# VectorE's order in two attention layers: the output's sum and statistics behind the first rotation, the input's low part ahead of the scores' subtractions

## The chip, the core and the metric

The kernel runs on one core of a Trainium2 chip. The metric is the device time of one execution in microseconds; the time before is 1267.22 us, the median of three runs from 1266.98 to 1267.90. The core has a matrix engine (TensorE, PE in the profile; its weight loads are PEld), a vector engine (VectorE, DVE), an activation engine (ScalarE, ACT), a general engine (GpSimd, POOL) and a queue that starts transfers (SyncE, SP). Each works through its own list of instructions in order and waits for the others by semaphores.

## The reference

The input has 16 batches of 256 tokens and 128 channels. A first block (gated convolution, attention within chunks of 64 keys, normalisation) is not touched by the change. Behind it come two layers, and one more normalisation. Of one layer:

```python
h = shift_token(x)                       # second half of the channels, one token back
q, k, v = split(h @ wqkv)                # 8 heads of 64
q, k = l2norm(q) * qs, l2norm(k) * ksc
q, k = rotary_xpos(q, k)                 # x * cos * scale + rotate_half(x) * sin * scale
o = local_attention(q, k, v)             # windows of 64 queries, 128 keys, softmax
x = x + o @ wo
h = layernorm(shift_token(x)) * lg + lb
a, g = split(h @ w1 + b1)
x = x + (a * gelu(g)) @ w2 + b2
```

After the second layer the result is `layernorm(x + layers(x))`, over the channels of each token.

## The kernel before

A batch is a unit; it has two tiles of 128 tokens. Both layers run as one pipeline of 32 units: two units make one turn, a turn has four steps, one per tile. In a step each engine works on several units at once: the attention of the present tile, the queries, keys and values of the unit ahead, and the second half (projection, normalisation, MLP) of units behind. `F_LATE` says how many steps behind: the statistics of the normalisation come 4 steps late, the products of the MLP 7, the output's sum 8, the last normalisation 9. The order on each engine is that in which `body` writes its calls, so it is fixed by hand; there is no scheduler.

On VectorE a step of the old order is: the maximum of the scores (L1313, two instructions), their subtraction (L1317, two), in tile 1 the input's low part (L1262) and the last chunk of the MLP's products (L1212), in the second layer the second residual (L1234), the normalised input (L1204), in tile 0 the output's sum (L1243, and in the second layer its statistics, L1195 and L1199), the first rotation (L1179, L1180, with the norms' sums L1182), the residual sum (L1277), the guard of the norm (L1190), the sum of the exponentials and its inverse (L1295, L1299), in tile 1 the other two products of the MLP (L1212), in tile 0 the statistics (L1195, L1199), and the second rotation with its guard. Tile 0 and tile 1 take turns.

Around it: GpSimd adds and scales what a rotation made (L713, L722, L725) and scales part of the weights (L763). ScalarE squares the queries and keys (L916), rounds the transposed input (L921), copies transposed weights (L1003) and transposed queries and keys (L937), and makes the exponentials (L1008; a table load stands ahead of it where the activation of the MLP went before). TensorE makes, in a step, the scores (L1592 and L1600), a transpose, a first query-key product, the transposed weights (L1614), the attention's output (L1639), a second query-key product (L1522), transposes of queries and keys (L1527), the weighted values (L1628), in tile 1 the value half of the hidden projection, a second transpose, the values' product, and last `down` (L1561), the MLP's output; the gate half of the hidden projection (L1540) is in tile 0.

The input enters the query-key products in two parts, a rounded one (L921) and the rest, the low part, which VectorE takes as transposed input minus rounded input. The second query-key product of tile 1 writes the bank in which the transposed input stood, so it waits for the low part (`f_read["hT"]`). `down` waits for all three products of the MLP (`u_done`). The scores wait for the last subtraction of the step before (`f_sub`).

Of the kernel before, what the change touches and what calls it, by code (L numbers as in the profile page):

```python
# [60 lines left out]
def wait(engine, sem, value):  # L61

    if isinstance(value, int) and value <= 0:
        return
    engine.wait_ge(sem, value)
# [107 lines left out]
def build(nc, t):  # L173

    ctx = ExitStack()
    with ctx:
        def sb(name, shape, dt=FP32):
            return ctx.enter_context(nc.sbuf_tensor(name, shape, dt))
# [109 lines left out]
        yo = [sb(f"yo{p}", [P, TILES, DIM]) for p in range(PAIR)]  # L288
# [82 lines left out]
        def f_steps(turn):  # L371

            for s in range(F_STEPS):
                yield (s, *divmod(s, TILES))
# [8 lines left out]
        def f_exists(turn, s, lag=0):  # L383

            if turn in ("first", "second"):
                return F_STEPS * (turn == "second") + s >= lag
            return turn not in ("drain", "drain2") or F_STEPS * (turn == "drain2") + s < lag
# [33 lines left out]
        def prepares(turn, p, ahead=1):  # L421

            return turn not in ("drain", "drain2") and not (turn == "last" and p + ahead >= PAIR)
# [612 lines left out]
        def _(dve):  # L1036
# [129 lines left out]
            def layers_program():  # L1166
# [18 lines left out]
                def guard(index, before, m):  # L1185

                    at = slice(F_HEADS * m, F_HEADS * (m + 1))
                    dve.wait_ge(norm_summed, index + 1)
                    wait(dve, rnorm_set, 4 * before + m + 1)
                    nc.vector.tensor_reduce(norm2[:, at], norm_floor[:, at, :], AX.X, ALU.max).then_inc(guarded, 1)  # L1190
# [45 lines left out]
                def finished(it, local, layer):  # L1236

                    par, unit, turn_of = local % PAIR, PAIR * it + local, local // PAIR
                    b, last_layer = unit - BATCH * layer, layer == LAYERS - 1
                    dve.wait_ge(f_made["down"], unit + 1)  # L1240
                    dve.wait_ge(resb_set if last_layer else mid_kept, b + 1)
                    wait(dve, m_out[par], 16 * (it + turn_of))
                    nc.vector.tensor_tensor(yo[par][:, :, :], f_bank("down", local, "middle")[:, 0:TILES * DIM].rearrange("p (t d) -> p t d", t=TILES),  # L1243
                                            resb[par][:, :, :], ALU.add).then_inc(f_read["down"], 1)
                    if last_layer:
                        dve.wait_ge(f_read["down"], unit + 1)
                        stats(yo[par], zstat[par], zmv[par], z_bn, z_stats, b)
# [11 lines left out]
                def low_part(it, local, turn):  # L1259

                    dve.wait_ge(hT_rounded, PAIR * it + local + 1)
                    nc.vector.tensor_tensor(fhT_low[local % PAIR][:, :], f_bank("hT", local, turn)[:, 0:SEQ],  # L1262
                                            fhT_high[local % PAIR][:, :].bitcast(FP32), ALU.subtract).then_inc(f_read["hT"], 1)
# [37 lines left out]
                def body(it, turn, layer_of):  # L1301
                    for s, p, tile in f_steps(turn):
                        n, unit = F_STEPS * it + s, PAIR * it + p

                        def late(kind):
                            return f_late(turn, s, kind)

                        if f_exists(turn, s):
                            e, m = fE[s % F_RING], fmx[s % 2]
                            both = [banks[k][:, :].rearrange("p (a k) -> p a k", a=4) for k in range(2)]  # L1310
                            dve.wait_ge(f_scored, n + 1)
                            for k in range(2):
                                nc.vector.tensor_reduce(m[:, k, :], both[k], AX.X, ALU.max).then_inc(f_max, 1)  # L1313
                            wait(dve, eT_made, 2 * (n - F_RING) + 2)
                            for k in range(2):
                                dve.wait_ge(f_max, 2 * n + k + 1)
                                ins = nc.vector.tensor_tensor(e[:, k, :, :], both[k], m[:, k, :].unsqueeze(2).broadcast_to([P, 4, F_KEYS]), ALU.subtract)  # L1317
                            ins.then_inc(f_sub, 1)
                        if tile == 1 and prepares(turn, p, 2):
                            low_part(it, p + 2, turn)  # L1320
                        if late("values") is not None:
                            mixed(it, late("values"), layer_of(late("values")))
                        if late("residual") is not None and layer_of(late("residual")) == LAYERS - 1:
                            both_residuals(it, late("residual"), LAYERS - 1)
                        if late("norm") is not None:
                            normalised(late("norm") % PAIR, PAIR * it + late("norm"))
                        if late("yo") is not None:
                            finished(it, late("yo"), layer_of(late("yo")))
                        if prepares(turn, p):
                            at = 2 * tile  # L1330
                            rotate(4 * (unit + 1) + at, 4 * (p + 1) + at, at, turn, layer_of(p + 1))
                        if f_exists(turn, s, F_XO_LAG):
                            attended(it, s, layer_of)
                        if prepares(turn, p):
                            guard(4 * (unit + 1) + 2 * tile, unit, 2 * tile)
                        if f_exists(turn, s):
                            exponentials_summed(n, s)
                        if late("z") is not None and layer_of(late("z")) == LAYERS - 1:
                            closed(it, late("z"))
                        if late("values") is not None:  # L1340
                            valued(it, late("values"), layer_of(late("values")))
                        if late("stats") is not None:
                            local = late("stats")
                            par = local % PAIR
                            dve.wait_ge(mn_in[par], 80 * (it + local // PAIR + 1))
                            stats(mn[par], mstat[par], mmv[par], m_bn, m_stats, PAIR * it + local)
                        if prepares(turn, p):
                            at = 2 * tile + 1
                            rotate(4 * (unit + 1) + at, 4 * (p + 1) + at, at, turn, layer_of(p + 1))
                            guard(4 * (unit + 1) + at, unit, at)  # L1350
# [392 lines left out]
```

## Time and profile before

| | |
|---|---|
| median of three runs | 1267.22 us |
| profiled execution | 1270.72 us |
| its span | 1268.9 us |
| PE busy | 1173.3 us (92%) |
| DVE busy | 1123.5 us (89%) |
| ACT busy | 945.6 us (75%) |
| POOL busy | 1022.9 us (81%) |

The profile is one execution, and its times are counted from the start of the span, which lies within the profiled execution's own time. The two layers run from about 560 us to the end. A timeline row gives the start and the length of an instruction, its engine and line, what it writes and reads, and in brackets how long the engine stood idle ahead of it and what it then got from whom. Names of buffers stand without their numbers, and a buffer that is used again keeps its first name: `wqkv` and `probs` hold transposed keys and queries in the layers, `qT` a rotation's result. PEclk is the granted clock of TensorE as a share of full speed. Some matmuls are missing from the trace, and an engine at work on several instructions at once starts the next before the row of the last ends.

### The profile page before, as it was taken

How to read it: one execution, taken by the hardware profiler on the slowest of the kernel's cores; microseconds unless marked ns; L12 is line 12 of the kernel's file. 1: busy time of each engine (PE TensorE's matmuls, PEld its weight loads, DVE VectorE, ACT ScalarE, POOL GpSimd, SP SyncE). 2: the span in 40 equal slices, each digit the busy share in tenths (PEclk: the TensorE clock that was granted, in tenths of full speed). 3: DMA queues.
4: the chain of work that ended last, by engine and by line, in shares of the span. 5: the costliest groups of instructions: out<-in, count | busy, mean ns of one | idle time of the engine just before them, and what ended most of it. 6: DMA issues, size and time to landing. Idle time of an engine off the chain costs nothing.

```text
span 1268.9 us, 36857 instructions
## 1 busy us (share of the span) xinstructions
PE 1173.3 (92%) x12416; PEld 980.3 (77%) x12416; DVE 1123.5 (89%) x2084; ACT 945.6 (75%) x1755; POOL 1022.9 (81%) x1285
## 2 busy tenths in 40 slices
PE   5899999999999999878899999999999898989975
PEld 4688888888888888766678788787877777777764
DVE  3899999999999999949989999999999999999963
ACT  3677777777777777746788888888888787787851
POOL 1688877777777777788999999999998989898941
PEclk8999999999999999989999999999999999999987
DMA  5100000000000000002122121112222221112110
GB/s 140 54 14 14 15 14 12 12 12 12 12 12 12 12 8 10 14 10 52 43 46 52 41 49 43 44 46 50 52 49 50 51 49 47 44 43 54 41 34 24
DMA packets 87053, 44.29 MB, mean 35 GB/s; under 512 B 43908, under 2 KB 80048, under 8 KB 86960
## 3 DMA queue, kind: packets, MB, share of 16 engines
q1 hardware_dynamic: 86960, 43.08, 13.6%
q8 instruction: 55, 0.90, 0.3%
q14 instruction: 38, 0.31, 0.1%
HBM read 19.99 MB, written 6.29 MB: 21 GB/s over the span
## 4 chain that ended last, share of the span: by engine, by line
PE 52%; DVE 25%; issue 12%; POOL 7%; ACT 2%; DVEq 1%; POOLq 0%; ACTq 0%
PE bank L1441 8%; PE bank L1422 8%; PE bank L1406 7%; PE bank L1561 4%; DVE f_sum L1295 4%; PE bank L1600 3%; PE bank L1380 3%; PE bank L1452 3%; PE bank L1540 3%; DVE qT L1180 3%; PE bank L1522 3%; DVE norm_floor L1182 2%; DVE uT L1212 2%; DVE qT L1179 2%; POOL probs L661 2%
## 5 line engine op out<-in xcount | busy, mean ns | idle before, releaser
L661 POOL TENSOR_TENSOR probs<-probs,coef 128x1024 f32<-128x1024 f32 x128 | 240.9, 1903 | 5.0
L722 POOL TENSOR_TENSOR rnorm<-norm,halves 128x8 f32<-128x8 f32 x128 | 211.3, 1651 | 0.0
L713 POOL TENSOR_TENSOR kT<-qT 128x512 f32<-128x512 f32 x128 | 163.5, 1277 | 39.5 <-DVE qT L1180 38.2
L1091 DVE TENSOR_REDUCE mx<-bank 128x16 f32<-128x1024 f32 x128 | 153.3, 1198 | 22.7 <-PE bank L1422 22.2
L1080 DVE TENSOR_REDUCE sums<-probs 128x16 f32<-128x1024 f32 x128 | 154.0, 1217 | 9.1 <-ACT probs L847 7.2
L847 ACT ACTIVATE probs<-probs 128x1024 f32<-128x1024 f32 x128 | 134.9, 1054 | 24.7 <-DVE probs L1097 21.9
L1097 DVE TENSOR_TENSOR probs<-bank,mx 128x1024 f32<-128x1024 f32 x128 | 149.8, 1212 | 0.0
L841 ACT ACTIVATE wT<-bank 128x512 f32<-128x512 f32 x256 | 138.3, 594 | 14.1 <-PE bank L1406 13.6
L725 POOL TENSOR_TENSOR kT<-kT,rnorm 128x512 f32<-128x512 f32 x128 | 133.6, 1044 | 10.0
L1406 PE MATMUL bank<-ident,probs 128*128 128x128 f32 x1024 | 136.9, 277 | 3.5 <-issue 2.9
L1422 PE MATMUL bank<-kT,qT 64*128 64x256 f32 x1024 | 130.2, 394 | 3.3 <-DVE probs L1097 3.0
L1441 PEld LDWEIGHTS bank<-wT,v 128*64 128x64 f32 x2048 | 111.3, 137 | 24.1 <-issue 16.3
L1441 PE MATMUL bank<-wT,v 128*64 128x128 f32 x2048 | 126.9, 277 | 1.8 <-DVE y L1113 1.3
L1406 PEld LDWEIGHTS bank<-ident,probs 128*128 128x128 f32 x1024 | 114.1, 142 | 18.5 <-issue 15.3
L1313 DVE TENSOR_REDUCE fmx<-bank 128x4 f32<-128x512 f32 x128 | 82.5, 686 | 39.0 <-PE bank L1600 38.7
L1422 PEld LDWEIGHTS bank<-kT,qT 64*128 64x128 f32 x1024 | 95.5, 190 | 27.0 <-issue 13.2
L1540 PE MATMUL bank<-hT,w 128*128 128x256 f32 (+1 forms) x384 | 98.4, 393 | 3.8 <-DVE uT L1212 2.3
L855 ACT ACTIVATE oT<-bank 128x256 f32<-128x256 f32 x128 | 47.3, 379 | 73.0 <-PE bank L1441 72.6
L1522 PE MATMUL bank<-wqkv_high,fhT_high 128*128 128x512 f32 x192 | 93.0, 484 | 7.3 <-DVE fhT_low L1262 5.4
L1179 DVE TENSOR_TENSOR qT<-bank,table 128x512 f32<-128x512 f32 x128 | 87.0, 680 | 1.8 <-ACT qT L916 1.5
L763 POOL TENSOR_TENSOR probs<-probs,f_rsum 128x640 f32<-128x640 f32 x64 | 80.4, 1256 | 8.2 <-DVE f_rsum L1299 8.2
L1180 DVE TENSOR_TENSOR qT<-bank,table 128x512 f32<-128x512 f32 x128 | 87.0, 680 | 0.0
(132 smaller groups left out, 3000.4 us busy)
## 6 DMA issues: line engine op xcount, KB each, us to landing
probs<-f_v SPq DMA_DIRECT2D x96, 128.0 KB, 2.3
res<-stage_x SPq DMA_DIRECT2D x48, 128.0 KB, 4.3
xn<-in_x SPq DMA_DIRECT2D x16, 128.0 KB, 2.1
xr<-in_x SPq DMA_DIRECT2D x16, 128.0 KB, 2.1
stage_x<-xo SPq DMA_DIRECT2D x32, 64.0 KB, 1.6
hn<-stage_x SPq DMA_DIRECT2D x32, 64.0 KB
mn<-mid SPq DMA_DIRECT2D x64, 32.0 KB
stage_x<-yo SPq DMA_DIRECT2D x16, 128.0 KB, 2.1
```

The source lines that it names most:

```text
L661: nc.gpsimd.tensor_tensor(out=e[:, :, :, :], in0=e[:, :, :, :], in1=coef[r % 2][:, 2, A_REP * at:A_REP * (at + 1), :].unsqueeze(3).broadca ...
L713: nc.gpsimd.tensor_tensor(out=qk[m][:, :, :], in0=on_self[m % 2][:, :, :], in1=on_partner[m % 2][:, :, :], op=ALU.add).then_inc(added, 1)
L722: nc.gpsimd.tensor_tensor(out=rnorm[:, at], in0=norm2[:, at], in1=halves[:, 0:F_HEADS], op=ALU.pow).then_inc(rnorm_set, 1)
L841: nc.scalar.activation(wT[2 * r + hp][:, :, :, :], banks[4 + hp][:, :], ACT.Copy).then_inc(wT_read, 1)
L847: nc.scalar.activation(e[:, :, :, :], e[:, :, :, :], ACT.Exp).then_inc(exp_done, 1)
L1080: nc.vector.tensor_reduce(sums[r][:, A_REP * at:A_REP * (at + 1), :], E[(s + at) % E_RING][:, :, :, :], AX.X, ALU.add).then_inc(sum_done, 1)
L1091: nc.vector.tensor_reduce(mx[s % 2][:, :, :], score_pair(s), AX.X, ALU.max).then_inc(max_set, 1)
L1097: nc.vector.tensor_tensor(E[s % E_RING][:, :, :, :], score_pair(s), mx[s % 2][:, :, :].unsqueeze(3).broadcast_to([P, A_REP, CHUNKS, CHUNK] ...
L1406: ins = nc.tensor.transpose(banks[4 + hp][:, P * (2 * kb + hh):P * (2 * kb + hh + 1)], e[:, 2 * hp + hh, 2 * kb:2 * kb + 2, :], ident[:, :])
L1422: ins = nc.tensor.matmul(banks[2 * half + a // 2][:, SEQ * (a % 2):SEQ * (a % 2 + 1)], qT[p][lo:lo + A_HD, A_REP * j + a, P * tile:P * (ti ...
L1441: ins = nc.tensor.matmul(bank[A_HD * hh:A_HD * (hh + 1), P * hp:P * (hp + 1)], v[ap][:, kb, A_HD * og:A_HD * (og + 1)], wT[2 * r + hp][:, ...
L1540: return nc.tensor.matmul(bank[0:rows, col:col + SEQ], w1[layer][:, at:at + rows], hT2[par][:, :], start=True, stop=True)
```

## The change

Two pieces of VectorE's step are written in another place; nothing else differs. The low part of tile 1 stands between the maximum and the subtractions instead of behind both, and the output's sum, with its statistics in the second layer, stands behind the first rotation, the residual sum and the guard instead of ahead of them.

```diff
                             for k in range(2):
                                 nc.vector.tensor_reduce(m[:, k, :], both[k], AX.X, ALU.max).then_inc(f_max, 1)
+                        if tile == 1 and prepares(turn, p, 2):
+                            low_part(it, p + 2, turn)
+                        if f_exists(turn, s):
                             wait(dve, eT_made, 2 * (n - F_RING) + 2)
                             for k in range(2):
                                 dve.wait_ge(f_max, 2 * n + k + 1)
                                 ins = nc.vector.tensor_tensor(e[:, k, :, :], both[k], m[:, k, :].unsqueeze(2).broadcast_to([P, 4, F_KEYS]), ALU.subtract)
                             ins.then_inc(f_sub, 1)
-                        if tile == 1 and prepares(turn, p, 2):
-                            low_part(it, p + 2, turn)
...
-                        if late("yo") is not None:
-                            finished(it, late("yo"), layer_of(late("yo")))
                         if prepares(turn, p):
                             at = 2 * tile
                             rotate(4 * (unit + 1) + at, 4 * (p + 1) + at, at, turn, layer_of(p + 1))
...
                         if prepares(turn, p):
                             guard(4 * (unit + 1) + 2 * tile, unit, 2 * tile)
+                        if late("yo") is not None:
+                            finished(it, late("yo"), layer_of(late("yo")))
                         if f_exists(turn, s):
                             exponentials_summed(n, s)
```

The new file has one line more from here on: the subtraction is L1320 there.

VectorE's row in tile 1 of a unit of the first layer before (`fmx` is the maximum, `probs<-bank,fmx` the subtraction, `fhT_low` the low part, `uT` the MLP's product, `hc` the normalised input):

```order
L1313 TENSOR_REDUCE fmx<-bank 128x4 x2
L1317 TENSOR_TENSOR probs<-bank,fmx 128x512 x2
L1262 TENSOR_TENSOR fhT_low<-bank,fhT_high 128x256
L1212 SCALAR_TENSOR_TENSOR uT<-bank,b_0,ge 85x256
L1204 SCALAR_TENSOR_TENSOR hc<-mn,mmv,mrstd 128x128 x2
L1179 TENSOR_TENSOR qT<-bank,table 128x512
```

and the same place now:

```order
L1313 TENSOR_REDUCE fmx<-bank 128x4 x2
L1262 TENSOR_TENSOR fhT_low<-bank,fhT_high 128x256
L1320 TENSOR_TENSOR probs<-bank,fmx 128x512 x2
L1212 SCALAR_TENSOR_TENSOR uT<-bank,b_0,ge 85x256
L1204 SCALAR_TENSOR_TENSOR hc<-mn,mmv,mrstd 128x128 x2
L1179 TENSOR_TENSOR qT<-bank,table 128x512
```

The low part has moved past the two subtractions; all that follows keeps its place.

VectorE's row in tile 0 of a unit of the second layer before (`yo` is the output's sum, `zstat` and `zmv` its statistics, `qT` and `norm_floor` the first rotation, `mid` the residual sum, `norm` the guard):

```order
L1317 TENSOR_TENSOR probs<-bank,fmx 128x512 x2
L1243 TENSOR_TENSOR yo<-bank,resb 128x256
L1195 BN_STATS zstat<-yo 128x6 x2
L1199 BN_AGGR zmv<-zstat 128x2 x2
L1179 TENSOR_TENSOR qT<-bank,table 128x512
L1180 TENSOR_TENSOR qT<-bank,table 128x512
L1182 TENSOR_REDUCE norm_floor<-qT 128x8
L1277 TENSOR_TENSOR mid<-bank,res 128x128
L1190 TENSOR_REDUCE norm<-norm_floor 128x8
L1295 TENSOR_REDUCE f_sum<-probs 128x8
```

and the same place now:

```order
L1320 TENSOR_TENSOR probs<-bank,fmx 128x512 x2
L1179 TENSOR_TENSOR qT<-bank,table 128x512
L1180 TENSOR_TENSOR qT<-bank,table 128x512
L1182 TENSOR_REDUCE norm_floor<-qT 128x8
L1277 TENSOR_TENSOR mid<-bank,res 128x128
L1190 TENSOR_REDUCE norm<-norm_floor 128x8
L1243 TENSOR_TENSOR yo<-bank,resb 128x256
L1195 BN_STATS zstat<-yo 128x6 x2
L1199 BN_AGGR zmv<-zstat 128x2 x2
L1295 TENSOR_REDUCE f_sum<-probs 128x8
```

The output's sum and its four statistics have moved past five instructions and stand just ahead of the sum of the exponentials.

## Rows read from the trace of the kernel before

**Rows 1.** Busy us by stretch: PE, PEld, DVE, ACT, POOL; then PEclk, DMA share, GB/s.

```profile
700.00:800.00 100.00, 97.44 (x1148) 80.05 (x1146) 92.64 (x203) 84.36 (x161) 93.49 (x81) 1.00 0.20 47
...
1100.00:1200.00 100.00, 91.81 (x1080) 74.63 (x1080) 92.62 (x221) 77.17 (x143) 90.35 (x84) 1.00 0.20 48
```

**Rows 2.** Waits from 620 to 920: us in total, times, longest.

```profile
PE bank L1561 <- DVE uT L1212: 6.3, 14, 0.5
```

**Rows 3.** Timeline, first layer, one unit: start us, length, instruction [idle before].

```profile
837.40 1.29 DVE L1313 TENSOR_REDUCE fmx<-bank 128x4 f32<-128x512 f32 x2 [0.23 <-PE bank L1600]
...
838.28 0.38 ACT L921 ACTIVATE fhT_high<-bank 128x256 fp32r<-128x256 f32 x1
838.61 1.28 DVE L1317 TENSOR_TENSOR probs<-bank,fmx 128x512 f32<-128x512 f32 x2
...
841.42 1.06 ACT L1008 ACTIVATE probs<-probs 128x1024 f32<-128x1024 f32 x1
...
843.11 1.20 DVE L1295 TENSOR_REDUCE f_sum<-probs 128x8 f32<-128x1024 f32 x1
...
844.47 0.85 DVE L1212 SCALAR_TENSOR_TENSOR uT<-bank,b,ge 128x256 f32<-128x256 f32 x2
...
845.38 1.60 PE L1561 MATMUL bank<-w,uT 128*128 128x128 f32 x12 [0.44 <-DVE uT L1212]
```

**Rows 4.** Timeline: the rounded copy and VectorE, stage's start and another unit.

```profile
567.73 0.36 ACT L921 ACTIVATE fhT_high<-bank 128x256 fp32r<-128x256 f32 x1
568.13 0.42 DVE L1262 TENSOR_TENSOR fhT_low<-bank,fhT_high 128x256 fp32r<-128x256 f32 x1 [7.74 <-ACT fhT_high L921]
...
777.82 0.38 ACT L921 ACTIVATE fhT_high<-bank 128x256 fp32r<-128x256 f32 x1
778.07 1.28 DVE L1317 TENSOR_TENSOR probs<-bank,fmx 128x512 f32<-128x512 f32 x2
```

**Rows 5.** Timeline, second layer: units from 1046 to 1099.

```profile
1046.09 1.29 DVE L1313 TENSOR_REDUCE fmx<-bank 128x4 f32<-128x512 f32 x2
1046.78 0.38 ACT L921 ACTIVATE fhT_high<-bank 128x256 fp32r<-128x256 f32 x1
...
1063.00 1.29 POOL L713 TENSOR_TENSOR kT<-qT 128x512 f32<-128x512 f32 x1 [1.40 <-DVE qT L1180]
...
1070.84 0.50 PE L1522 MATMUL bank<-wqkv_high,fhT_high 128*128 128x512 f32 x1 [0.57 <-DVE fhT_low L1262]
...
1073.10 0.59 ACT L937 ACTIVATE probs<-bank 128x512 f32<-128x512 f32 x1
...
1074.23 0.60 PE L1527 MATMUL bank<-ident,kT 128*128 128x128 f32 x4
...
1076.88 1.60 PE L1561 MATMUL bank<-w,uT 128*128 128x128 f32 x12 [1.35 <-DVE uT L1212]
...
1079.78 1.29 DVE L1313 TENSOR_REDUCE fmx<-bank 128x4 f32<-128x512 f32 x2 [0.87 <-PE bank L1600]
...
1098.60 1.60 PE L1561 MATMUL bank<-w,uT 128*128 128x128 f32 x12 [1.27 <-DVE uT L1212]
```

**Rows 6.** Timeline, two stalls of TensorE; then a slice's busy time and clock.

```profile
989.51 1.60 PE L1561 MATMUL bank<-w,uT 128*128 128x128 f32 x12 [1.62 <-DVE uT L1212]
...
1207.97 1.78 PE L1561 MATMUL bank<-w,uT 128*128 128x128 f32 x12 [2.04 <-DVE uT L1212]
...
1212.11 1.29 DVE L1313 TENSOR_REDUCE fmx<-bank 128x4 f32<-128x512 f32 x2 [2.29 <-PE bank L1600]
...
1209.00:1210.00 1.00, 1.00 (x9) 0.69 (x12) 0.78 (x3) 0.00 (x0) 1.00 (x2) 0.60 0.46 127
```

**Rows 7.** Timeline, the drain: residual sum and hidden projection.

```profile
1234.19 0.29 DVE L1277 TENSOR_TENSOR mid<-bank,res 128x128 f32<-128x128 f32 x1 [1.64 <-PE bank L1639]
...
1235.16 1.99 PE L1540 MATMUL bank<-hT,w 128*128 128x256 f32 x8
```

## The prediction

> **What bounds the kernel now.** I read four views, in this order: the busy time by stretch, the waits of the stretch in question, the timeline of one unit of each layer on all engines, and the granted clock. The change touches only the two layers behind the attention stage, so everything before about 560 us is left alone.
>
> By stretch, no engine is full in the layers: in the first one TensorE is busy for 97.4 us of 100 and VectorE for 92.6, in the second TensorE for 91.8 and VectorE for 92.6 [rows 1]. So the bound is a loop through both. In the first layer TensorE waits in nearly every unit for VectorE's last product ahead of `down` (14 waits, 6.3 us, [rows 2]). One unit of the first layer shows the loop [rows 3]: the scores of tile 1 end and VectorE takes the maximum at 837.40; from there it is never idle until the two products that start at 844.47; `down` on TensorE follows at 845.38, after 0.44 us of idleness. From `down` to the scores of the next tile 1 TensorE runs through. What VectorE does between that maximum and those products is therefore paid in full. Tile 0 is not on this loop: before the maximum of tile 1 VectorE waits 0.23 us for the scores.
>
> In the second layer VectorE has more to do (the output's statistics, the second residual, the last normalisation). There it is busy from the maximum of tile 0 to the products of tile 1, and TensorE is the one that waits: 1.62, 1.35 and 1.27 us ahead of `down` [rows 5, 6]. Ten units wait like that, five of them 1.35 to 1.62 us and five 1.27 or 1.28 (one row of each kind and the longest stand there). Once `down` and the next scores are through, 2.90 us after `down` began (1076.88 to 1079.78, [rows 5]), VectorE goes on.
>
> **The change part by part.** No instruction is added or removed; two are moved on VectorE.
>
> *Output's sum and statistics behind the rotation (tile 0).* In the first layer only the sum moves, in the second the sum and four statistics with it. Both places lie between the same two waits, behind the maximum of tile 0 and in front of the sum of exponentials, so VectorE's own length is the same: 0. What starts earlier is the first rotation and with it GpSimd, which idled 1.40 us for it in a unit of the second layer [rows 5]. GpSimd is not on either loop, so I count 0 for this too; at most it takes away waits of TensorE that end in a later wait anyway. What is made later is the bank of `down`: the next user is the hidden projection. The only place where the new order puts the sum behind something slow is the drain: the residual sum there waits for TensorE until 1234.19, the output's sum now follows it, about 0.2 us later, and takes about 0.4; TensorE wants the bank at 1235.16 [rows 7]. About 0.3 us are left, so 0.
>
> *Low part in front of the subtractions (tile 1), first layer.* The low part needs ScalarE's rounded copy. In the old order two subtractions stood before it and the copy was long there. In the new order VectorE is ready for it when the first subtraction used to start, 838.61; the copy runs from 838.28 for 0.38 us, to 838.66 [rows 3]. From the end of such a copy to the start of the low part behind it takes 0.04 us where VectorE stood waiting (567.73 + 0.36 to 568.13, [rows 4]). So VectorE waits 838.66 + 0.04 - 838.61 = 0.09 us. In other units the copy is later: 777.82 + 0.38 + 0.04 - 778.07 = 0.17 us [rows 4]. Of the 17 units with this work in the first layer, 13 have the first pattern and 4 the second: 13 x 0.09 + 4 x 0.17 = 1.9 us. Queued behind the waiting low part are both subtractions and all of VectorE up to the products, which is the critical piece; TensorE then gets `down` that much later. The copy will not move forward, as it hangs on ScalarE's row of work behind TensorE's own matmuls. From below the cost is 0 (if the copy should end 0.1 us sooner; a gain is left out, as the piece holds the same instructions), from above 17 x 0.17 = 2.9 us; I take 1.9, as both patterns are read from rows.
>
> The subtractions themselves come later by the low part, 0.42 us [rows 4] at most. This is covered: the exponential starts only at 841.42, behind a table load, and the sum of exponentials at 843.11 is 0.6 us behind its end (841.42 + 1.06 = 842.48, [rows 3]).
>
> *Low part, second layer.* There ScalarE's copy comes earlier against the maximum: in the latest of the ten units it ends at 1046.78 + 0.38 = 1047.16, 1.07 us after the maximum's start at 1046.09 [rows 5], and VectorE is ready 1.21 us after it (837.40 to 838.61, [rows 3]). It does not wait, and its length stays: 0. TensorE gains: the second query-key product no longer waits 0.57 us for the low part [rows 5]. It cannot use this fully, as the second transpose needs its bank read by ScalarE, at 1073.10 + 0.59 = 1073.69; with 0.05 for the hand-over it starts at 1073.74 in place of 1074.23 [rows 5], 0.49 earlier. `down` still waits for VectorE's products. So the stall ahead of `down` does not shrink, it grows: from 1.35 to about 1.84 us, from 1.27 to 1.76 at most, and in the first long one from 1.62 to about 2.1.
>
> That is where the clock comes in. A stall of 1.62 us left the clock at its upper level; ahead of the stall of 2.04 us TensorE did nothing either, and there the granted clock fell from 1.0 to 0.5 (2.4 to 1.2 GHz): the slice from 1209 to 1210 has 0.60 as its mean, so the fall was at about 1209.2, 1.2 us after work had begun again [rows 6]. `down` and the scores then took until 1212.11 instead of 2.90 us: 1212.11 - 1207.97 - 2.90 = 1.24 us more, all of it on VectorE's loop, which stood idle for 2.29 us. The first long stall moves above 2.04, the other four to 1.84, midway between the two observed cases, the five short ones to 1.76 or less, nearer to the harmless one. I take 3 falls of the ten possible, the first long one and half of the other four: 3 x 1.24 = 3.7 us. The bounds are 0 falls (0 us) and ten (12.4 us).
>
> The Trainium skill, "TensorE: Matmul & The Clock Gate", section "Part 1: The HAM clock gate", says that the gate follows how busy the array has lately been and knows two levels only. The trace agrees with the levels: 0.5 and 1.0 are what the rows grant at full slices. By that rule joining two short idle pieces into one long piece can cost time although the total of idleness is the same, which speaks against this change: the sum is 5.6 us by it, and 1.9 if only the total counted.
>
> **Sum.** 0 + 1.9 + 0 + 3.7 = 5.6 us. The profiled execution took 1270.72 us (span 1268.9 and 1.8 around it), 3.5 over the median of the three runs shown, 1267.22. On its own time the sum gives 1276.3, against the median 1272.8 us.
>
> **Rivals.**
> - *The clock never falls* (1.84 us is still harmless): only the first layer's waits are left, 1.9 us, so 1269.1. For it: the row at 1.62 us. Against it: the distance to 2.04 is short and the first long stall passes it.
> - *All ten stalls fall*: 1.9 + 12.4 = 14.3, so 1281.5. Against it: the short stalls stay within 0.14 us of one that cost nothing.
> - *Nothing is felt*: the copy comes in time, the clock holds; 1267.2. For it: 0.09 us is close to the resolution of the hand-overs. Against it: 17 units show it alike.
> - *Faster*: the wait that disappears at the low part (0.57 us, in ten units 5.7 at most) is worth its length, since the chain through TensorE, and not VectorE's row, sets when the products can start; 1261.5. It decides if the value projections are what the products wait for. Against it: in the trace the products start right behind VectorE's previous instruction, and TensorE idles for them, not the other way round.
>
> **How the numbers follow.** Forecast (first layer's waits and some falls) 0.52; no falls 0.24; all or nearly all fall 0.05; nothing felt 0.10; faster 0.09. A change under 0.2% (2.5 us) cannot be told from none here. "No falls" with 1.9 us lies within it and "nothing felt" too: same 0.34. Forecast with at least one fall (3.1 us) and the heavy case are slower: 0.57. Faster 0.09. Range: below 1266.9 lies about the faster case, above 1277.0 (more than six falls) about as much, so 1266.9 to 1277.0.
>
> **What would show it.** In the profile after: in the first layer the low part's rows carry a wait for ScalarE's copy of about 0.1 us and the period of a unit grows by that; in the second TensorE's waits for the low part are gone, the waits ahead of `down` read 1.6 to 2.1 us, and slices at clock 0.5 appear between 980 and 1200, each with a longer wait of VectorE for the scores. GpSimd's wait for the first rotation shrinks by about 1 us. The prediction is wrong if a second-layer unit (21.7 us from one `down` to the next, 1076.88 to 1098.60) becomes shorter, or if the clock stays up and the first layer's units keep their length.

## The result: 26 us slower

The changed kernel took 1293.39 us (median of four runs, 1289.25 to 1294.60) against 1267.10 us (1266.79 to 1267.90) of the kernel before beside it: a ratio of 1.0201, 95% interval 1.0177 to 1.0224. Forecast were 1272.8 us, with a range up to 1277.0. The sign was right; the size was nearly five times too small (26.3 us in place of 5.6).

Lines of the changed kernel from L1314 on stand one to three lower than before: the subtractions are L1320, the scores L1593 and L1601, `down` L1562. Busy time by stretch (PE, PEld, DVE, ACT, POOL, then PEclk, DMA share, GB/s), changed kernel, to set against [rows 1] and [rows 6]:

```profile
700.00:800.00 100.00, 96.31 (x1141) 78.92 (x1140) 92.53 (x204) 83.64 (x159) 93.34 (x80) 1.00 0.20 47
1100.00:1200.00 100.00, 89.23 (x973) 72.88 (x972) 87.92 (x205) 71.79 (x133) 84.65 (x77) 0.93 0.18 45
1186.00:1187.00 1.00, 1.00 (x7) 1.00 (x7) 1.00 (x3) 0.00 (x0) 1.00 (x2) 0.50 0.76 227
```

The first layer has hardly changed. In the second every engine is less busy, VectorE by 4.7 us in 100, and the clock's mean is 0.93 in place of 1.00. So more waiting is the loss, and part of it is a TensorE at half its clock.

*First layer.* The timeline of the changed kernel, one unit (start, length, instruction, idle time ahead of it):

```profile
838.90 1.29 DVE L1313 TENSOR_REDUCE fmx<-bank 128x4 f32<-128x512 f32 x2 [0.24 <-PE bank L1601]
...
839.78 0.38 ACT L921 ACTIVATE fhT_high<-bank 128x256 fp32r<-128x256 f32 x1
840.19 0.42 DVE L1262 TENSOR_TENSOR fhT_low<-bank,fhT_high 128x256 fp32r<-128x256 f32 x1
...
846.98 1.60 PE L1562 MATMUL bank<-w,uT 128*128 128x128 f32 x12 [0.54 <-DVE uT L1212]
...
867.32 1.58 PE L1562 MATMUL bank<-w,uT 128*128 128x128 f32 x12 [0.68 <-DVE uT L1212]
```

VectorE was ready for the low part at 838.90 + 1.21 = 840.11 (1.21 from the first maximum to the next instruction, as in [rows 3]) and began at 840.19, 0.03 behind the copy's end: 0.08 us of waiting, as forecast. From the `down` near 643 us to that near 928 there are 14 units; they take 284.38 us in place of 282.64. That is +1.7 us.

*Second layer.* The same view, one unit of each kernel. Before:

```profile
1070.37 1.64 POOL L722 TENSOR_TENSOR rnorm<-norm,halves 128x8 f32<-128x8 f32 x1
...
1071.09 0.41 DVE L1234 TENSOR_TENSOR resb<-mid,res 128x256 f32<-128x256 f32 x1
...
1072.09 1.04 POOL L725 TENSOR_TENSOR kT<-kT,rnorm 128x512 f32<-128x512 f32 x1
```

After, from one `down` to the next:

```profile
1163.07 1.60 PE L1562 MATMUL bank<-w,uT 128*128 128x128 f32 x12 [2.19 <-DVE uT L1212]
...
1169.80 1.28 POOL L713 TENSOR_TENSOR kT<-qT 128x512 f32<-128x512 f32 x1 [0.97 <-DVE qT L1180]
...
1178.88 1.04 POOL L725 TENSOR_TENSOR kT<-kT,rnorm 128x512 f32<-128x512 f32 x1
1178.95 0.47 DVE L1212 SCALAR_TENSOR_TENSOR uT<-bank,b,ge 85x256 f32<-85x256 f32 x1
1179.34 0.86 DVE L1234 TENSOR_TENSOR resb<-mid,res 128x256 f32<-128x256 f32 x1
...
1180.13 0.60 DVE L1204 SCALAR_TENSOR_TENSOR hc<-mn,mmv,mrstd 128x128 f32<-128x128 f32 x2
...
1185.58 2.89 PE L1562 MATMUL bank<-w,uT 128*128 128x128 f32 x12 [2.15 <-DVE uT L1212]
...
1190.07 1.29 DVE L1313 TENSOR_REDUCE fmx<-bank 128x4 f32<-128x512 f32 x2 [2.47 <-PE bank L1601]
```

Two things are to be seen. The second residual's sum (L1234, two inputs in SBUF) takes 0.86 us and not 0.41. GpSimd's multiply of 512 columns (L725) used to begin 1.00 us behind it and now begins 0.46 us ahead of it; VectorE's instruction ends 0.28 us behind the multiply's end (1178.88 + 1.04 = 1179.92). In the next unit it takes 1.23, and so on by turns in ten units; in all ten it ends 0.27 to 0.29 us behind the multiply's end. Then the stall ahead of `down` is 2.15 us, and `down` takes 2.89 us and not 1.60: the clock has fallen, and VectorE waits 2.47 us for the scores where it waited 0.87 [rows 5]. The falls are in nine of these ten units; the one unit without, 1163.07 to 1185.58, takes 22.51 us, most of those with one 24.0 to 24.1; the units of the kernel before take 21.72 and 21.97 by turns.

At the passage between the layers, where no clock falls, it is the normalised input that GpSimd holds, 1.39 us for its two instructions in place of 0.60 (changed kernel, timeline):

```profile
943.63 0.41 DVE L1234 TENSOR_TENSOR resb<-mid,res 128x256 f32<-128x256 f32 x1
943.95 1.26 POOL L725 TENSOR_TENSOR kT<-kT,rnorm 128x512 f32<-128x512 f32 x1
943.96 1.39 DVE L1204 SCALAR_TENSOR_TENSOR hc<-mn,mmv,mrstd 128x128 f32<-128x128 f32 x2
```

**Theory A**, formed on these rows: taking the output's sum out of the way of the first rotation starts GpSimd earlier; its row of work is shifted against VectorE's, and its 512-wide instructions now stand where VectorE has an instruction with two SBUF inputs on the loop. That lengthens the stall, and the longer stall brings the falls. **Its rival** is the forecast itself: GpSimd's earlier start is free, and all of the loss is the low part's move, with more falls than I took.

### The profile page after: what moved, and what is told of

The parts are those of the page before. It is cut to its first block, busy times and chain, and to the rows that moved or that the text cites. A ratio compares the mean times of both kernels' runs of the same rounds, so it can differ in the third digit from the quotient of the medians.

```text
span 1291.0 us, 36857 instructions
## 1 busy us (share of the span) xinstructions
PE 1182.9 (92%) x12416; PEld 988.5 (77%) x12416; DVE 1132.6 (88%) x2084; ACT 946.7 (73%) x1755; POOL 1027.6 (80%) x1285
## 4 chain that ended last, share of the span: by engine, by line
PE 49%; DVE 25%; issue 12%; POOL 8%; ACT 3%; DVEq 1%; POOLq 0%; ACTq 0%
PE bank L1442 7%; PE bank L1423 7%; PE bank L1407 7%; PE bank L1562 5%; DVE f_sum L1295 3%; PE bank L1523 3%; PE bank L1381 3%; PE bank L1601 3%; PE bank L1453 3%; DVE uT L1212 3%; DVE norm_floor L1182 3%; DVE qT L1180 2%; DVE qT L1179 2%; POOL kT L713 2%; POOL probs L661 2%
## 5 line engine op out<-in xcount | busy, mean ns | idle before, releaser
L713 POOL TENSOR_TENSOR kT<-qT 128x512 f32<-128x512 f32 x128 | 163.4, 1277 | 58.8 <-DVE qT L1180 58.8
L722 POOL TENSOR_TENSOR rnorm<-norm,halves 128x8 f32<-128x8 f32 x128 | 210.2, 1643 | 0.0
L1091 DVE TENSOR_REDUCE mx<-bank 128x16 f32<-128x1024 f32 x128 | 153.3, 1199 | 22.8 <-PE bank L1423 22.4
L725 POOL TENSOR_TENSOR kT<-kT,rnorm 128x512 f32<-128x512 f32 x128 | 136.0, 1062 | 10.0
L1442 PEld LDWEIGHTS bank<-wT,v 128*64 128x64 f32 x2048 | 111.5, 138 | 24.1 <-issue 16.3
L1407 PEld LDWEIGHTS bank<-ident,probs 128*128 128x128 f32 x1024 | 113.9, 141 | 18.6 <-issue 15.3
L1562 PE MATMUL bank<-w,uT 128*128 128x128 f32 (+1 forms) x384 | 65.0, 333 | 45.0 <-DVE uT L1212 45.0
L1562 PEld LDWEIGHTS bank<-w,uT 128*128 128x128 f32 (+1 forms) x384 | 58.1, 236 | 58.4 <-DVE uT L1212 34.7
L970 ACT ACTIVATE hT<-bank,ln_b,ln_g 128x256 f32<-128x256 f32 x32 | 18.1, 566 | 108.0 <-PE bank L1546 108.0
```

Of the source, the lines that this page charges most:

```text
L713: nc.gpsimd.tensor_tensor(out=qk[m][:, :, :], in0=on_self[m % 2][:, :, :], in1=on_partner[m % 2][:, :, :], op=ALU.add).then_inc(added, 1)
L722: nc.gpsimd.tensor_tensor(out=rnorm[:, at], in0=norm2[:, at], in1=halves[:, 0:F_HEADS], op=ALU.pow).then_inc(rnorm_set, 1)
L725: nc.gpsimd.tensor_tensor(out=qk[m][:, :, :], in0=qk[m][:, :, :], in1=rnorm[:, at].unsqueeze(2).broadcast_to([P, F_HEADS, F_HD]), op=ALU.m ...
L1091: nc.vector.tensor_reduce(mx[s % 2][:, :, :], score_pair(s), AX.X, ALU.max).then_inc(max_set, 1)
L1407: ins = nc.tensor.transpose(banks[4 + hp][:, P * (2 * kb + hh):P * (2 * kb + hh + 1)], e[:, 2 * hp + hh, 2 * kb:2 * kb + 2, :], ident[:, :])
L1442: ins = nc.tensor.matmul(bank[A_HD * hh:A_HD * (hh + 1), P * hp:P * (hp + 1)], v[ap][:, kb, A_HD * og:A_HD * (og + 1)], wT[2 * r + hp][:, ...
```

## The experiments

All times are medians; each group of runs stands beside its own runs of the kernel before. In the diffs "before" and "changed" name the kernel that is edited.

**One half of the change each.** Before, with only the output's sum moved (and in the second run only the low part):

```diff
-                        if late("yo") is not None:
-                            finished(it, late("yo"), layer_of(late("yo")))
...
                             guard(4 * (unit + 1) + 2 * tile, unit, 2 * tile)
+                        if late("yo") is not None:
+                            finished(it, late("yo"), layer_of(late("yo")))
```

> Only the output's sum and statistics go behind the rotation; the low part stays where it was. Theory of the forecast (GpSimd's earlier start costs nothing, all of the loss is the low part's wait): about the time before, 1267 us, within 1.5 us; the residual sum (0.41 us before) keeps 0.41. Theory A (GpSimd, released earlier, now has its 512-wide multiply in hand when VectorE comes to the residual sum, and VectorE's instruction with two SBUF inputs is held until that ends): the residual sum takes 0.86 and 1.22 us by turns in the second layer as in the changed kernel, the stall before `down` is about 0.5 to 0.8 us longer than 1.3, the clock falls in some units; first layer unchanged. 10 x 0.64 + 2.3 for the transition = 8.7 us without falls, up to 8.7 + 10 x 1.5 = 24 with a fall in each unit: 1276 to 1291 us.

Measured: 1282.43 us (before 1270.07), ratio 1.0103, interval 1.0075 to 1.0132. Timeline, output's sum alone moved:

```profile
1128.63 1.04 POOL L725 TENSOR_TENSOR kT<-kT,rnorm 128x512 f32<-128x512 f32 x1
...
1129.09 0.87 DVE L1234 TENSOR_TENSOR resb<-mid,res 128x256 f32<-128x256 f32 x1
...
1135.33 1.60 PE L1561 MATMUL bank<-w,uT 128*128 128x128 f32 x12 [1.82 <-DVE uT L1212]
```

The residual sum is held in all ten units, 0.86 to 0.88 and 1.23 or 1.24; the first layer's units keep 20.2 us. The rival is out: the half that I put at nothing costs 13 us by itself (1.03% of 1267). The profiled execution was the longest of the five, 1289.68 us, with seven falls in the ten units.

> Only the low part goes ahead of the subtractions; the output's sum and statistics stay in front of the rotation. Theory of the forecast: this is the whole loss, 1.9 us in the first layer and 0 to 3.7 us in the second, so if the measured 1293 is this theory's with more falls, this kernel is near 1290 us. Theory A: the residual sum stays at 0.41 us, since GpSimd starts as late as before; the stall before `down` grows from 1.3 to at most 1.8, with falls in few or no units: 1268 to 1273 us.

Measured: 1275.19 us, ratio 1.0056 (1.0034 to 1.0079), some 7 us: far from the 1290 of the forecast's theory, and 2 us above theory A's range. Timeline, low part alone moved:

```profile
1060.29 1.61 PE L1562 MATMUL bank<-w,uT 128*128 128x128 f32 x12 [1.48 <-DVE uT L1212]
1082.26 2.93 PE L1562 MATMUL bank<-w,uT 128*128 128x128 f32 x12 [1.71 <-DVE uT L1212]
```

The residual sum keeps 0.41. The stall grows to 1.48 and 1.70 by turns, yet a unit without a fall takes 21.72 or 21.97 us, just as before: what TensorE gains earlier it waits for later, at no cost. Three of ten units have a fall. The two halves alone make 13 + 7 = 20 us; together they make 26. The intervals of the two halves (9.5 to 16.7 and 4.3 to 10.0 us) also allow plain addition. What the traces show is that each half lengthens the same stall: 1.82 to 2.11 and 1.44 to 1.96 us alone, 2.15 to 2.40 together.

**GpSimd held back.** Changed, with GpSimd made to wait, in the second layer, for the output's sum of the step:

```diff
+                        shown = f_late(turn, s, "yo")
+                        if prepares(turn, p) and shown is not None and layer_of(shown) == LAYERS - 1:
+                            wait(pool, f_read["down"], PAIR * it + shown + 1)
                         if prepares(turn, p):
                             sums(4 * (unit + 1) + 2 * tile, 2 * tile)
```

> The changed kernel, but in the second layer GpSimd waits for the output's sum of that step before it adds the first chunk's halves, so that it starts about as late as in the kernel before. VectorE's order is untouched. Theory A: the residual sum is back at 0.41 us in the ten units, the stall before `down` falls from 2.2 to about 1.8, units without a clock fall take about 22 us and with one 23.3: 1272 to 1283 us. Rival (VectorE's new order alone makes the loss, whenever GpSimd starts; GpSimd later can only cost): 1293 us or more.

Measured: 1278.03 us, ratio 1.0081 (1.0053 to 1.0109). An added wait makes the changed kernel 15 us faster. Timeline (L1237 is the residual sum here, L1565 `down`):

```profile
1040.66 1.60 PE L1565 MATMUL bank<-w,uT 128*128 128x128 f32 x12 [1.71 <-DVE uT L1215]
...
1056.05 1.64 POOL L722 TENSOR_TENSOR rnorm<-norm,halves 128x8 f32<-128x8 f32 x1
...
1056.56 0.41 DVE L1237 TENSOR_TENSOR resb<-mid,res 128x256 f32<-128x256 f32 x1
...
1062.26 1.60 PE L1565 MATMUL bank<-w,uT 128*128 128x128 f32 x12 [1.48 <-DVE uT L1215]
```

VectorE's order is that of the changed kernel, the residual sum is back at 0.41, and two units without a fall take 21.60 + 22.06 us, as two units before (21.72 + 21.97). Three units of ten have a fall. At the passage between the layers this wait does not help: the normalised input still takes 1.39 us at 944.38, and the residual sum 1.22 at 967.03.

**The instruction or its place.** Changed, with the residual sum and the normalised input exchanged on VectorE:

```diff
-                        if late("residual") is not None and layer_of(late("residual")) == LAYERS - 1:
-                            both_residuals(it, late("residual"), LAYERS - 1)
                         if late("norm") is not None:
                             normalised(late("norm") % PAIR, PAIR * it + late("norm"))
+                        if late("residual") is not None and layer_of(late("residual")) == LAYERS - 1:
+                            both_residuals(it, late("residual"), LAYERS - 1)
```

> The changed kernel, with the residual sum and the normalised input of the MLP in the other order on VectorE. If it is the place in GpSimd's 512-wide multiply that stretches whichever instruction with two SBUF inputs stands there (theory A), the normalised input, 0.60 us for its two instructions in the changed kernel's second layer, takes 1.06 and 1.4 us by turns, the residual sum behind it goes back to 0.41, and the time stays within 4 us of the changed kernel's 1293. Rival (the residual sum is slow for a reason of its own, as its inputs that come by DMA): the sum stays at 0.86 and 1.22 and the normalised input at 0.60.

Measured: 1294.16 us, ratio 1.0212 (1.0191 to 1.0233). Timeline, two units:

```profile
1038.06 1.04 POOL L725 TENSOR_TENSOR kT<-kT,rnorm 128x512 f32<-128x512 f32 x1
...
1038.51 1.01 DVE L1204 SCALAR_TENSOR_TENSOR hc<-mn,mmv,mrstd 128x128 f32<-128x128 f32 x2
...
1039.44 0.42 DVE L1234 TENSOR_TENSOR resb<-mid,res 128x256 f32<-128x256 f32 x1
...
1062.02 1.58 POOL L725 TENSOR_TENSOR kT<-kT,rnorm 128x512 f32<-128x512 f32 x1
1062.10 0.60 DVE L1204 SCALAR_TENSOR_TENSOR hc<-mn,mmv,mrstd 128x128 f32<-128x128 f32 x2
1062.62 1.26 DVE L1234 TENSOR_TENSOR resb<-mid,res 128x256 f32<-128x256 f32 x1
```

In nine of the ten units the normalised input is now the one held (0.99 to 1.37 us), and the residual sum behind it is free. In the unit of the last three rows the two engines start within 0.08 us, and here VectorE got through first: the normalised input keeps 0.60, GpSimd's multiply takes 1.58 in place of 1.04, and the residual sum behind it is then held. It is the place, not the instruction.

**The clock by itself.** Changed, with TensorE kept at work in the stall by matmuls whose results `down` overwrites; then the same in the kernel before; then the changed kernel with both remedies:

```diff
                     if kind == "down":
+                        if layer == LAYERS - 1:
+                            for c in range(6):
+                                hidden(0, c % (F_CHUNKS - 1), SEQ * (c % 2))
                         pe.wait_ge(u_done, F_CHUNKS * (unit + 1))
```

> The changed kernel, but in the second layer TensorE runs six further matmuls of the hidden form into the bank of `down` ahead of its wait for u, whose results are overwritten; about 6 x 0.24 = 1.4 us, inside the stall of 2.2. If the falls of the clock follow from this stall, they go and with them about 15 us: about 1278 us, units of about 22.5 us, the residual sum still 0.86 and 1.22. Rival (the falls have another cause, or the unit is set by VectorE's and GpSimd's turn and not by TensorE's clock): the period stays near 24.0 and the time near 1293.

> The kernel before with the same six overwritten matmuls ahead of `down` in the second layer, to which the changed kernel with filler is compared. Theory A: the stall before `down` is 1.3 us there and the six matmuls take 1.4, so a steady unit takes 21.8 to 22.0; what falls the kernel before has at the end of the second layer go: 1262 to 1269 us, and the changed kernel with the filler alone (1278) stands 10 to 14 us over it, 10 x 0.7 of which are the held residual sums. Rival (the falls cost the changed kernel little, its 26 us are waits): the distance stays 20 us or more.

> The changed kernel with both remedies: GpSimd held until the output's sum, and six overwritten matmuls ahead of `down`, both in the second layer. Theory A (the loss is the low part's wait in the first layer, GpSimd's 512-wide instructions that hold VectorE in the second, and the clock falls that follow from the longer stall): the residual sum 0.41, no falls in the second layer's steady units, these 21.8 us as before; left are 2 us in the first layer and 1 to 3 us at the passage between the layers: 2 to 5 us over the kernel before with the same filler. Rival (VectorE's order costs by itself as well): 8 us or more over it.

Measured: 1278.33 us for the changed kernel, 1278.85 for the kernel before (ratio 1.0095, 1.0074 to 1.0116), 1279.24 with GpSimd held as well. The ten units are free of falls in all three, but the times of the second and third were not what I expected. I had mis-sized the filler, as the trace of the kernel before with it shows:

```profile
1057.93 2.75 PE L1540 MATMUL bank<-hT,w 128*128 128x256 f32 x12
1060.52 1.50 PE L1564 MATMUL bank<-w,uT 128*128 128x128 f32 x12
```

A matmul of this form is two instructions in the trace, so six take 2.75 us; `down` no longer waits at all, and with the filler in front of it a unit takes 22.4 to 22.9 us in all three kernels, whether the residual sum is held or not. That the first of these runs came out at the 1278 us expected shows that the falls went; the number itself was luck. So the filler was fitted to the stall, four matmuls in the changed kernel and two in the kernel before:

> The changed kernel with four overwritten matmuls of the hidden form ahead of `down` in the second layer, in place of six. The trace of the first filler showed 0.46 us for each (two instructions of 0.23), 2.75 us together, longer than the stall of 2.2; four take 1.84 and fit in. Theory A: no falls in the steady units, so these take 22.3 to 22.5 us (21.84 and the held residual sum, 0.64 on average), the residual sum still 0.86 and 1.22: 1273 to 1279 us. Rival (the six matmuls hid a unit that would take 24 without them): 1285 or more.

> The kernel before with two such matmuls, 0.92 us, inside its stall of 1.3. Theory A (six were too long there, which alone made that kernel 12 us slower): units of 21.7 to 22.0, no or fewer falls at the end: 1262 to 1268 us. Rival (a matmul ahead of `down` costs by its presence): 1272 or more. The distance from the changed kernel with the short filler is then what the change costs without the clock: by theory A 9 to 13 us.

Measured: 1272.33 us (ratio 1.0052, 1.0029 to 1.0074) and 1265.71 us (0.9970, 0.9955 to 0.9985). They stand 6.6 us apart by their medians and about 10 by their ratios (0.82% of 1267), where 9 to 13 were expected. Whether the changed kernel with GpSimd held and a filler that fits would come down to the kernel before was not run. Timeline, changed kernel with four:

```profile
1148.82 1.60 PE L1565 MATMUL bank<-w,uT 128*128 128x128 f32 x12 [0.58 <-DVE uT L1212]
...
1165.10 0.88 DVE L1234 TENSOR_TENSOR resb<-mid,res 128x256 f32<-128x256 f32 x1
...
1171.34 1.60 PE L1565 MATMUL bank<-w,uT 128*128 128x128 f32 x12 [0.44 <-DVE uT L1212]
```

The residual sum is still held, but no unit of the ten has a fall, and they take 22.41 and 22.52 us. The clock's share can now be read. From the `down` near 926 to 928 us, the last but one of the first layer, over thirteen units, the kernel before takes 281.74 us, the changed one 304.95, the changed one with this filler 289.64. So 23.2 us were lost there: 15.3 went with the falls, and 7.9 stay without any (5.7 in nine steady units, where the residual sum is held, 1.7 in the two of the passage, where the normalised input is, 0.5 in the remaining two; the nine falls cost 1.7 us each by this).

**A better place for work on VectorE.** Before, with the normalised output (L1255) behind the product that `down` waits for; and then the residual sum behind that too:

```diff
-                        if late("z") is not None and layer_of(late("z")) == LAYERS - 1:
-                            closed(it, late("z"))
                         if late("values") is not None:
                             valued(it, late("values"), layer_of(late("values")))
+                        if late("z") is not None and layer_of(late("z")) == LAYERS - 1:
+                            closed(it, late("z"))
```

> The kernel before, with one other edit: VectorE's normalised output (two instructions, 0.57 us, in tile 1 of the second layer) goes behind the product for u that `down` waits for. Theory A reads the second layer as one loop, VectorE's work from the scores to u, then `down`, then the next scores, with 0.96 us of VectorE's idle time behind u: the 0.57 us moves into that idle time, the stall before `down` falls from 1.3 to 0.75 and a unit from 21.84 to 21.3; over 11 to 14 units 6 to 8 us, some falls at the end gone too: 1256 to 1263 us, if GpSimd has no 512-wide instruction in hand there (its root of the norms starts then). Rival (GpSimd's or ScalarE's turn sets the unit, or the two instructions now meet GpSimd's multiply and take 1.3): 1267 or more.

> The kernel with the normalised output behind u, and the residual sum (0.41 us, 0.33 until the next begins) behind that too, in the 0.43 us of VectorE's idle time that is left there. Theory A: the stall before `down` goes from 0.80 to 0.47, a unit from 21.33 to 21.0, over 10 units 3 us: 1254 to 1258 us. Rival (the first layer's unit shows that TensorE keeps some 0.4 to 0.5 us of stall and the chunk's rotation, now later, sets the end): 1258 to 1262, no gain over the kernel without this edit (1259.5).

Measured: 1259.48 us (ratio 0.9942, 0.9915 to 0.9969) and 1255.65 us (0.9896, 0.9877 to 0.9915). Timeline of the first:

```profile
1096.60 0.60 DVE L1255 SCALAR_TENSOR_TENSOR zo<-yo,zmv,zrstd 128x128 f32<-128x128 f32 x2
1096.74 1.60 PE L1561 MATMUL bank<-w,uT 128*128 128x128 f32 x12 [0.76 <-DVE uT L1212]
...
1099.64 1.29 DVE L1313 TENSOR_REDUCE fmx<-bank 128x4 f32<-128x512 f32 x2 [0.43 <-PE bank L1600]
```

and of the second:

```profile
1093.62 1.60 PE L1561 MATMUL bank<-w,uT 128*128 128x128 f32 x12 [0.42 <-DVE uT L1212]
```

The loop is what [rows 5] showed: VectorE's work between the scores and that product, then `down`, then the scores. What is taken out of it and put into VectorE's idle time (0.87 or 0.96 us, then 0.35 or 0.43) shortens the unit, to 21.21 and 21.46, then to 20.87 and 21.39. The second kernel is 12 us faster than the kernel before, the best of all.

The same edit on the changed kernel:

> The changed kernel with VectorE's normalised output behind u. Theory A with the falls tied to the stall before `down`: the stall goes from 2.15-2.40 to 1.6-1.85, a length at which two other kernels had 3 falls (1.48 and 1.70 us) and 7 falls (1.84 and 2.10) in ten units where the changed kernel has 9; so some 3 to 5 falls fewer at 1.5 us and 10 x 0.57 us of path: 1279 to 1284 us. Rival (falls do not follow the stall's length): 9 falls, 1287 us.

Measured: 1281.17 us, ratio 1.0110 (1.0088 to 1.0133), 12 us less than the changed kernel. Timeline:

```profile
1064.70 1.39 DVE L1255 SCALAR_TENSOR_TENSOR zo<-yo,zmv,zrstd 128x128 f32<-128x128 f32 x2
1064.84 1.60 PE L1562 MATMUL bank<-w,uT 128*128 128x128 f32 x12 [1.79 <-DVE uT L1212]
1064.91 1.04 POOL L725 TENSOR_TENSOR kT<-kT,rnorm 128x512 f32<-128x512 f32 x1
```

The time lies in the expected range, but not as expected. With GpSimd early, the moved instructions meet its multiply too (1.39 in place of 0.57), and VectorE then comes to the next maximum 3.28 or 3.57 us after `down` began, in place of 2.90. So the stall is shorter, yet a unit without a fall takes 22.30 or 22.67 us, on average no less than the 22.41 and 22.52 of the changed kernel with the fitted filler: the 10 x 0.57 us did not come. What came are the falls, four in the ten units and not nine: 9.8 us in the thirteen units of above, and 3.2 us behind them.

**Stall and falls.** The profiled executions without a filler, sorted by the stall ahead of `down` in the ten steady units of the second layer:

| kernel | stall, us | units with a fall |
|---|---|---|
| before, normalised output and residual behind | 0.42 to 0.82 | 0 |
| before, normalised output behind | 0.76 to 1.12 | 0 |
| before | 1.27 to 1.62 | 0 |
| low part alone | 1.44 to 1.96 | 3 |
| changed, GpSimd held | 1.48 to 1.96 | 3 |
| changed, normalised output behind | 1.64 to 1.91 | 4 |
| output's sum alone | 1.82 to 2.11 | 7 |
| changed, exchanged | 2.09 to 2.35 | 9 |
| changed | 2.15 to 2.40 | 9 |

Falls come the more often the longer TensorE stood still. No single length divides them: with the low part alone a unit with 1.71 us of stall fell, another with 1.70 did not. Six traces have the same stall of 1.80 or 1.81 us ahead of the last `down` of the first layer (947 to 950 us), in front of which no filler stands: in four of them the clock fell behind it (GpSimd held, the changed kernel with six matmuls, both remedies, and changed with the normalised output behind), in two it did not (changed, and changed with four matmuls).

## Why the prediction was wrong, point by point

- *Output's sum behind the rotation, "GpSimd is not on either loop, so I count 0 for this too"*: this is the step that failed. Moved by itself it costs 13 us. Its argument looked at waits alone, and in these GpSimd hardly stands: from 1040 to 1190 us of the kernel before, it ends no wait of VectorE or of TensorE's matmuls, only one of a weight load (0.4 us at most). But its instructions and VectorE's hold one another without any semaphore. Held back to about its old start, GpSimd gives 15 us back. That VectorE's own list keeps its length was true in instructions and false in time, since one of them went from 0.41 to 0.86 or 1.23 us.
- The rows that could have warned me are in the trace of before, but not among those I read: there the normalised output took 1.34 us at 1205.70, beside GpSimd's L713, and 1.57 at 1225.76, beside L763, where 0.57 is its usual length:

```profile
1205.35 1.27 POOL L713 TENSOR_TENSOR kT<-qT 128x512 f32<-128x512 f32 x1
...
1205.70 1.34 DVE L1255 SCALAR_TENSOR_TENSOR zo<-yo,zmv,zrstd 128x128 f32<-128x128 f32 x2
```

- *Low part, first layer, 1.9 us*: right; +1.7 over 14 units, with 0.08 us of waiting in the unit shown.
- *Low part, second layer, 3 falls, 3.7 us*: about right for this half alone. The stall grew less than I worked out (1.70 and 1.48 in place of 1.84 and 1.76), three units of ten fell, and low part alone cost about 7 us where the sum said 5.6. The price of a fall was too small: from 22.51 to 24.03 us in the changed kernel, 1.5 and not 1.24.
- *The rival "all ten stalls fall", 5%*: it is what happened in nine units of ten, but not by its mechanism alone. It had the stalls at 1.76 to 1.84 us and the first at about 2.1; GpSimd's hold took all ten to 2.15 and more. Its 1281.5 us is also short, since a fall cost more than 1.24 us and it has nothing of the 7.9 us that stay without falls.
- *GpSimd's wait for the first rotation shrinks by about 1 us*: 0.97 us in the unit shown (1169.80), from 1.40, so it shrank by 0.43. The addition (L713) itself starts 1.35 us earlier, counted from tile 0's maximum (3.84 us behind it in place of 5.19); but GpSimd was also through with its work ahead of it 0.92 us earlier, so most of the gain went into an earlier GpSimd and not into a shorter wait.
- *Rivals with less or no loss*: the waits that vanished at the low part were worth nothing, as the argument said; with the low part alone a unit without a fall kept its 21.72 and 21.97 us.

The forecast's own base: its profiled execution was 3.5 us over its median. The two profiled spans differ by 22.1 us (1268.9 and 1291.0): 2.0 in front of the thirteen units, 23.2 in them, -3.1 behind them.

## What to carry to other kernels

Starting an engine earlier is also an edit to the engine whose instructions its own can hold: for each moved release, lay GpSimd's long instructions beside VectorE's instructions with two SBUF inputs, before and after, and ask what is held. When an instruction's length differs from its usual one, find out what ran beside it before calling an engine off the path. And price an edit by where the idle time of the bounding engine is: what moved there won 12 us in the kernel before, with no instruction less. In the changed kernel the same idle time was no longer free of GpSimd, and the same move won falls only.

## What the runs showed of the hardware

In these runs VectorE's instructions with two SBUF inputs and GpSimd's tensor operations on 512 or 640 columns excluded one another: one of the two made progress only when the other was through. In the changed kernel the residual sum ended 0.27 to 0.29 us behind the multiply's end in all ten units, whether it had begun 0.08 to 0.15 us behind the multiply's start or 0.45 to 0.47. The product for u, which takes one of its two inputs from a bank, kept its 0.47 us beside the same multiply (1178.95). With the exchange, GpSimd's multiply went from 1.04 to 1.58 us where VectorE got through first. The Trainium skill, "SBUF — State Buffer", section "Who interferes with whom", states this for a VectorE instruction with two SBUF inputs and a GpSimd instruction that reads SBUF, and that the order of issue decides who is blocked. These runs agree where the starts lie 0.3 us or more apart (the residual sum begun 0.46 us behind the multiply was held, and one begun 0.32 us ahead of it at 943.63 was not). At 0.1 us and less the rows do not tell: the instruction that began 0.08 us behind GpSimd's got through first at 1062.10 (exchange), and one that began 0.09 us behind was held at 1011.35 (changed). One instruction does not fit: GpSimd's root of the norms (L722, two SBUF inputs of 8 columns, 1.64 us) did not hold VectorE for its length. Beside it the residual sum took 0.41 us in all ten units before, and with GpSimd held. The measurement decides here; why, no run shows.

In these runs a fall of the clock (from 1.0 to 0.5, 2.4 to 1.2 GHz) stands behind TensorE's idleness and goes with it: four matmuls without any use, put into the stall, took the falls out of the ten units and 21 us off the changed kernel (1293.4 to 1272.3, the end of the kernel included, where such matmuls also lie). The Trainium skill, "TensorE: Matmul & The Clock Gate", section "Part 1: The HAM clock gate", has the clock follow how busy the array was; the table of stalls agrees. The section also says that the gate's watch runs freely, not from the kernel's start; by that, two units with the same stall could fare differently by where in the watch it lies. No run here tests this, and why of two such units one falls and the other does not stays open.
